# Layer 1's input rows stored in sorted order for the first half of a two-layer graph kernel

## The diff under test

h2 of sorted tiles 0 to 15 is written to `table1` by plain DMAs of the SyncE queue in sorted order, tile s to rows 128 s to 128 s + 127; tiles 16 to 31 are scattered by GpSimd in node order as before. As both groups' ranges of rows hold the same nodes as before, `table1` has a row for every node, but a node of the first group now has its sorted position as its row number. Each `table0` row grows by two columns (512 + 16 + 2 = 530 floats), one of which holds the node's row number in `table1`; VectorE copies it for each gathered neighbour into `idx_all` in place of the node number. For nodes of the first group ScalarE's queue writes these numbers in one strided DMA of 2048 four-byte elements, once their ranks are known; the other nodes' numbers come with their row. The pairs of layer 1 get theirs from the per-node records, with a second gathered record. Semaphores that these stores share with earlier loads count further. The core of the diff:

```diff
@@ -22,7 +22,8 @@
 SEGP = SEGW + 8
 SLOTS = 16
 BUFS = 4
-ROW = D + 2 * HEADS
+M = D + 2 * HEADS
+ROW = M + 2
 NPAIR = 10000
 PP = 125
 PCOL = NPAIR // PP
...
@@ -40,7 +41,7 @@
 CAPS = tuple(SORTED_CAPS[PLACE.index(i)] for i in range(GT))
 NCLASS = SLOTS + 1
 RECW = SLOTS + 1
-NATW = SLOTS + 2
+NATW = SLOTS + 3
 QUAD = 4
 QUADS = TILES // QUAD
...
@@ -914,7 +920,7 @@
                 if t == 3:
                     sp.dma_start(b4_row[:], b4.partition_broadcast(P)).then_inc(weights1_in, 16)
                 if t == 2:
-                    sp.wait_ge(dummy_made, 3)
+                    sp.wait_ge(dummy_made, 5)
                     sp.dma_start(table0_rows[TILES], dummy).then_inc(dummy_stored, 16)
                 if t == 26:
                     load_records(0)
...
@@ -935,11 +941,16 @@
                              ).then_inc(score_zeroed, 16)
             sp.wait_ge(score_zeroed, 16 * 8)
             sp.dma_start(bk_row[:], bk.partition_broadcast(P)).then_inc(late_in, 16)
-            for s in range(AWAY):
-                sp.wait_ge(x2_ready, s + 1)
-                if s >= BUFS:
-                    sp.wait_ge(x2_stored[s % BUFS], 16 * (FRONT_USES + s // BUFS))
-                sp.dma_start(x2_rows[s], x_row(s)).then_inc(x2_stored[s % BUFS], 16)
+            for i in range(GT + QUAD):
+                if i < AWAY:
+                    sp.wait_ge(x2_ready, i + 1)
+                    if i >= BUFS:
+                        sp.wait_ge(x2_stored[i % BUFS], 16 * (FRONT_USES + i // BUFS))
+                    sp.dma_start(x2_rows[i], x_row(i)).then_inc(x2_stored[i % BUFS], 16)
+                if i >= QUAD:
+                    s = i - QUAD
+                    sp.wait_ge(h2_made, s + 1)
+                    sp.dma_start(table1_rows[s], h2_sb[s % QUAD]).then_inc(h2_stored_first[s % QUAD], 16)
             sp.wait_ge(x2_ready, TILES)
             sp.dma_start(bq_row[:], bq.partition_broadcast(P)).then_inc(late_in, 16)
             sp.wait_ge(w1_summed, 2 * QUADS)
...
@@ -1074,16 +1085,16 @@
                 if s == 15:
                     pool.wait_ge(hit_idx_ready, 1)
                     pool.wait_ge(nat_stored, 16)
-                    g.indirect_dma_start(hit_nat[:], None, nat_dram,
-                                         bass.IndirectOffsetOnAxis(ap=hit_sub[:, 0:1], axis=0),
-                                         bounds_check=N - 1, oob_is_err=False).then_inc(hit_in, 16)
-                if s >= 18:
-                    scatter_h2(s - 18)
-            for s in range(TILES - 18, TILES):
+                    for rows, idx in ((hit_nat, hit_sub), (hit_nat_obj, hit_obj)):
+                        g.indirect_dma_start(rows[:], None, nat_dram, bass.IndirectOffsetOnAxis(ap=idx[:, 0:1], axis=0),
+                                             bounds_check=N - 1, oob_is_err=False).then_inc(hit_in, 16)
+            for s in range(GT, TILES):
                 scatter_h2(s)
 
             for n in range(QUAD):
-                pool.wait_ge(h2_stored[n], 16 * QUADS)
+                pool.wait_ge(h2_stored_first[n], H2_BASE + 16 * (GT // QUAD))
+                pool.wait_ge(h2_stored[n], 16 * ((TILES - GT) // QUAD))
+            pool.wait_ge(hit_idx_ready, 2)
             for n, idx in enumerate((hit_sub, hit_obj)):
                 g.indirect_dma_start(hit_h[n], None, table1, bass.IndirectOffsetOnAxis(ap=idx[:, 0:1], axis=0),
                                      bounds_check=N - 1, oob_is_err=False).then_inc(hit_in, 16)
...
@@ -1138,8 +1149,11 @@
                 if t >= 2:
                     act.wait_ge(wh_stored[u], 16 * (t // 2))
                 s.copy(wh_row[u][:, 0:D], bank[2 + u][:]).then_inc(wh_copied, 1)
-                s.copy(wh_row[u][:, D:ROW], bank[4 + u][:, 0:2 * HEADS]).then_inc(wh_copied, 1)
-                act.wait_ge(wh_copied, 2 * t + 2)
+                s.copy(wh_row[u][:, D:M], bank[4 + u][:, 0:2 * HEADS]).then_inc(wh_copied, 1)
+                if t == 0:
+                    act.wait_ge(dummy_made, 5)
+                s.copy(wh_row[u][:, M:M + 1], node[:, t, SLOTS:SLOTS + 1]).then_inc(wh_copied, 1)
+                act.wait_ge(wh_copied, 3 * t + 3)
                 act.dma_start(table0_rows[t], wh_row[u]).then_inc(wh_stored[u], 16)
 
             def spread(t):
...
@@ -1185,6 +1199,13 @@
                 turn_copy(t)
                 if t >= 1:
                     copy_table(t - 1)
+                if t == 26:
+                    for u in both:
+                        act.wait_ge(wh_stored[u], 16 * 12)
+                    act.wait_ge(rank_ready, 1)
+                    act.dma_start(table0[0:GN, :].rearrange("(t p) c -> p t c", p=P)[:, :, M:M + 1],
+                                  node[:, 0:GT, SLOTS + 2:SLOTS + 3], allow_slow_non_contiguous=True
+                                  ).then_inc(dummy_stored, 16)
             copy_table(TILES - 1)
 
             def probabilities(t):
...
@@ -1228,8 +1249,10 @@
 
             def layer1_input(t):
                 act.wait_ge(ln2_ready, t // QUAD + 1)
-                if t >= QUAD:
-                    act.wait_ge(h2_stored[t % QUAD], 16 * (t // QUAD))
+                if QUAD <= t < GT + QUAD:
+                    act.wait_ge(h2_stored_first[t % QUAD], H2_BASE + 16 * (t // QUAD))
+                elif t >= GT + QUAD:
+                    act.wait_ge(h2_stored[t % QUAD], 16 * ((t - GT) // QUAD))
                 s.activation(h2_sb[t % QUAD], x_row(t), ACT.Relu, bias=ln2_shift[:, t:t + 1],
                              scale=ln2_scale[:, t:t + 1]).then_inc(h2_made, 1)
...
@@ -1524,6 +1548,11 @@
                     dve.wait_ge(consts_made, N_CONSTS)
                     seq(v.tensor_scalar(node[:, :, SLOTS], self_key[:], -1.0, None, ALU.add))
                     link(v.tensor_scalar(pad_key[:], self_key[:, 0:1], float(N), None, ALU.add))
+                    dve.wait_ge(dummy_made, 3)
+                    v.tensor_scalar(dummy[:, M:M + 1], pad_key[:], -1.0, None, ALU.add).then_inc(dummy_made, 1)
+                    seq(v.tensor_scalar(node[:, :, SLOTS + 2], self_key[:], -1.0, None, ALU.add))
+                    link(v.memset(wh_row[0][:, M:ROW], 0.0))
+                    v.memset(wh_row[1][:, M:ROW], 0.0).then_inc(dummy_made, 1)
                     dve.wait_ge(weights0_in, 48)
                     for n in both:
                         for half in both:
...
@@ -1570,6 +1599,9 @@
                 link(v.tensor_scalar(place_end, rank_hi, -2.0, float(2 * GT - 2), ALU.mult, ALU.add))
                 link(v.tensor_scalar(place, rank_hi, 2.0, 1.0, ALU.mult, ALU.add))
                 link(v.tensor_tensor(place, place, place_end, ALU.min))
+                if n == 0:
+                    link(v.scalar_tensor_tensor(out=node[:, group(0), SLOTS + 2], in0=place, scalar=float(P), in1=rank_lo,
+                                                op0=ALU.mult, op1=ALU.add))
                 position = node[:, group(n), SLOTS + 1]
                 link(v.scalar_tensor_tensor(out=position, in0=rank_lo, scalar=float(GT), in1=place,
                                             op0=ALU.mult, op1=ALU.add))
...
@@ -1605,7 +1637,8 @@
                 e, lrelu = score_e[0][:, 0:k1, :], score_e[1][:, 0:k1, :]
                 dve.wait_ge(gath_in[t % GSEMS], gathered(t))
                 link(v.tensor_tensor(e, ring[:, at:at + k1, D:D + HEADS],
-                                     ring[:, own, D + HEADS:ROW].unsqueeze(1).to_broadcast([P, k1, HEADS]), ALU.add))
+                                     ring[:, own, D + HEADS:M].unsqueeze(1).to_broadcast([P, k1, HEADS]), ALU.add))
+                seq(v.tensor_copy(idx_all[:, t, 0:caps(t)], ring[:, at:own, M]))
                 link(v.scalar_tensor_tensor(out=lrelu, in0=e, scalar=ALPHA, in1=e, op0=ALU.mult, op1=ALU.max))
                 link(v.tensor_reduce(row_max[:], lrelu.rearrange("p k h -> p h k"), X_AXIS, ALU.max))
                 v.tensor_tensor(e, lrelu, row_max[:].unsqueeze(1).to_broadcast([P, k1, HEADS]), ALU.subtract
...
@@ -1711,7 +1744,9 @@
                 v.tensor_copy(flag_f[:, 7:8], flag_f[:, 6:7]).then_inc(node_ready, 1)
 
             def hits_target():
-                dve.wait_ge(hit_in, 16)
+                dve.wait_ge(hit_in, 32)
+                seq(v.tensor_copy(hit_sub[:], hit_nat[:, SLOTS + 2:SLOTS + 3]))
+                seq(v.tensor_copy(hit_obj[:], hit_nat_obj[:, SLOTS + 2:SLOTS + 3]))
                 link(v.scalar_tensor_tensor(out=hit_e[:, 0:SLOTS], in0=hit_nat[:, 0:SLOTS], scalar=hit_obj1[:, 0:1],
                                             in1=iota[:, 1:SLOTS + 1], op0=ALU.is_equal, op1=ALU.mult))
                 link(v.tensor_reduce(hit_slot[:], hit_e[:, 0:SLOTS], X_AXIS, ALU.add))
```

More of the change, by code:

```diff
@@ L299, in gnn_kernel @@
         hit_nat = sb("hit_nat", [P, NATW])
+        hit_nat_obj = sb("hit_nat_obj", [P, NATW])
         hit_att = sb("hit_att", [P, HEADS])
@@ L411, in gnn_kernel @@
         h2_made = sem("h2_made")
+        h2_stored_first = x_in
+        H2_BASE = 16 * (TILES // BUFS)
```

(22 more changed lines are left out.)

## What the kernel has to compute

```python
h = relu(layernorm(x))                              # layer 0
Wh = einsum('nf,hfd->hnd', h, W)                    # 8 heads of 64
e = leaky_relu((Wh @ a1)[:, :, None] + (Wh @ a2)[:, None, :], 0.2)
att = softmax(where(adj > 0, e, NEG))
enc = elu(att @ Wh), heads side by side
x = x + W4(relu(W3(relu(W2(relu(W1 enc + b1)) + b2)) + b3)) + b4
h = relu(layernorm(x))                              # layer 1
scores = zeros; scores[sub, obj] = (q[sub] * k[obj]).sum(-1) / 8   # 10000 pairs, kept where adj > 0
scores[~adj] = -inf; scores[i, i] = 1e-7
x = x + softmax(scores).sum(heads) / 8 @ h
```

## The kernel as it stood

| what | us |
|---|---|
| median of 3 runs (913.63 to 916.48) | 913.93 |
| profiled execution, its time | 915.72 |
| profiled execution, its span | 913.4 |
| TensorE busy | 603.1 (66%) |
| VectorE busy | 591.6 (65%) |
| GpSimd busy | 582.5 (64%) |
| ScalarE busy | 284.7 (31%) |
| 188 layer-0 gathers, GpSimd busy / idle before them | 188.4 / 57.3 |
| 156 layer-1 gathers, GpSimd busy / idle before them | 157.7 / 47.6 |
| 32 scatters of h2, GpSimd busy / idle before them | 31.7 / 43.1 |

### One profiled run, no edit

One profiled execution on the slowest core, in us unless ns is written; L12 is line 12 of the kernel. 1 busy time (PEld: TensorE's weight loads), 2 busy tenths in 40 slices (PEclk: granted clock), 3 DMA queues, 4 the chain that ended last, 5 costly groups with the idle time before them and its releaser, 6 DMA issues. The chain is left out here.

```text
span 913.4 us, 8352 instructions
## 1 busy us (share of the span) xinstructions
PE 603.1 (66%) x2112; PEld 330.3 (36%) x2112; DVE 591.6 (65%) x1575; ACT 284.7 (31%) x590; POOL 582.5 (64%) x571
## 2 busy tenths in 40 slices
PE   2888873967721437898498787881384786729673
PEld 2544441534411434554265454430131332214231
DVE  4589999799995747997778877860270434522421
ACT  4575554545510102234144343442020111110110
POOL 7878760060277777777777777234647777777772
PEclk9899896989975778999699899995686978969887
DMA  9999999979988958788777777225534667755562
GB/s 283 330 350 344 346 347 396 353 263 384 368 258 248 165 165 252 209 244 230 218 239 227 211 201 207 94 80 200 172 91 121 193 213 243 227 180 174 177 186 92
DMA packets 100837, 211.88 MB, mean 232 GB/s; under 512 B 24120, under 2 KB 25909, under 8 KB 100786
## 3 DMA queue, kind: packets, MB, share of 16 engines
q0 software_dynamic: 39008, 110.48, 41.8%
q1 hardware_dynamic: 57170, 92.18, 30.4%
q10 hardware_dynamic: 4608, 8.65, 2.6%
HBM read 187.04 MB, written 31.52 MB: 239 GB/s over the span
## 5 line engine op out<-in xcount | busy, mean ns | idle before, releaser
L1050 POOL DMA_INDIRECT arena<-table,idx_all x188 | 188.4, 1002 | 57.3 <-issue 56.7
L1429 PE MATMUL bank<-arena 128*128 128x512 f32 x312 | 163.7, 686 | 90.3 <-DMA arena<-table,idx_all 73.6
L1096 POOL DMA_INDIRECT arena<-table,idx_all x156 | 157.7, 1011 | 47.6 <-issue 45.7
L1510 DVE FIND_INDEX8 arena<-ones,arena 128x8 uint32<-128x520 f32 x256 | 177.4, 694 | 0.0
L1312 PE MATMUL bank<-arena 128*128 128x512 f32 x256 | 129.8, 654 | 36.4 <-ACT arena L1133 36.4
L1429 PEld LDWEIGHTS bank<-arena 128*128 128x128 f32 x312 | 67.0, 220 | 186.9 <-issue 158.6
L1353 PE MATMUL bank<-ident,arena 128*128 128x128 f32 x752 | 94.9, 286 | 53.5 <-DVE arena L1623 53.5
L1006 POOL DMA_INDIRECT pair_adj<-in_adj_dram,pair_idx x80 | 102.1, 1276 | 25.6 <-issue 24.7
L1353 PEld LDWEIGHTS bank<-ident,arena 128*128 128x128 f32 x752 | 89.3, 149 | 73.1 <-DVE arena L1623 66.4
L1806 DVE TENSOR_TENSOR bank<-bank,x_all 128x512 f32<-128x512 f32 x32 | 22.3, 696 | 132.1 <-PE bank L1429 132.0
L1623 DVE TENSOR_TENSOR arena<-arena,bank 128x2048 f32<-128x2048 f32 (+8 forms) x32 | 105.2, 3287 | 1.1
(11 more groups left out here) (212 smaller groups left out, 806.4 us busy)
## 6 DMA issues: line engine op xcount, KB each, us to landing
arena<-in_adj_dram SPq DMA_DIRECT2D x31, 2048.0 KB, 15.5
table<-arena ACTq DMA_DIRECT2D x32, 264.0 KB, 6.2
x_all<-in_x_dram SPq DMA_DIRECT2D x32, 256.0 KB, 11.9
arena<-table,idx_all POOLq DMA_INDIRECT x344, 3.8
x_dram<-x_all SPq DMA_DIRECT2D x12, 256.0 KB, 3.6
x_all<-x_dram SPq DMA_DIRECT2D x12, 256.0 KB, 3.8
arena<-in_adj_dram SPq DMA_DIRECT2D x2, 1024.0 KB, 8.9
score_dram<-zeros SPq DMA_DIRECT2D x8, 256.0 KB, 5.9
```

The lines of the kernel that those rows point to most:

```text
L1050: g.indirect_dma_start(ring[:, at + k, :], None, table0, bass.IndirectOffsetOnAxis(ap=idx_all[:, s, column:column + 1], axis=0), bounds_ch ...
L1096: g.indirect_dma_start(ring[:, RING1[j] + k, 0:D], None, table1, bass.IndirectOffsetOnAxis(ap=idx_all[:, t, k:k + 1], axis=0), bounds_chec ...
L1429: last = mm(bank[j % 4][:], edge_diag[j % 2][:, k, :], ring[:, RING1[j] + k, 0:D], start=(k == 0), stop=(k == caps(t) - 1))
L1510: found_at = v.max_index(found[u][:, g, :], ones8[:], adj_sb[b][:, g, :])
```

## On the chip

Run time went down by 1.6%.

The changed kernel takes 902.0 us (median of 4, 899.21 to 902.19) against 915.2 us (median of 4, 913.63 to 916.74) for the kernel before on the same chip: ratio 0.9844, 95% interval 0.9826 to 0.9861, 13 us faster.

The account below looks back on a forecast made before the run. GpSimd's back-to-back indirect transfers were taken to bound the kernel where the change acts. 913.9 - 17.0 + 1.3 + 1 + 2 = 901.2 us; predicted 901 us, range 893 to 911.

Parts of the forecast that it names:

- Counting only the slots ahead of the last gather: GpSimd, layer 0: thirteen of sixteen removed scatters stand between gathers, 1.31 us each, 17.0 us off; three others fall in a wait.
- the second record gather: GpSimd: an added transfer that gives back 1.3 us.
- VectorE's copies: VectorE: one copy of about 0.2 us per tile, hidden by idle time except in the first tiles, costing 1 us.
- The front's 2 us: Before the first gather: a further ScalarE copy per tile and the strided write of 2048 four-byte pieces, estimated at 2 us.
- The drain: Behind the last layer-0 gather, to the last scatter: MLP of the last tiles, keeps its 54 us.
- The way to the other side: Layer-0 gathers: DMA engines become the limit, front delayed 10 us, end about 918 us; slower by over 0.3%: chance 0.10.

Follow-up runs that it names:

- the stores alone: Kernel before plus only SyncE's direct stores of h2 tiles 0 to 15, without index columns; layer 1 gathers other rows: 900.25 us, ratio 0.9827.
- the columns alone: Changed kernel with all 32 h2 tiles scattered by GpSimd in node order again, the index columns otherwise kept: 921.26 us, ratio 1.0050.

## Afterwards

### Why the prediction was right, and where its parts were off

- **Main cause.** In layer 0 GpSimd issues one indirect transfer after another, each 1.00 us with 0.30 us between, and before the change it waits for nobody. Thirteen of the scatters taken away stood ahead of the last gather; without them the first-to-last gather stretch went from 302.9 to 287.5 us and the kernel from 915.2 to 902.0 us. Putting 13 transfers of only 9.7 KB back in their places brought it to 918.83 us (916.21 us for the kernel before beside it), while seven such transfers behind the last gather left it at 902.3 us. So the gain is GpSimd's issue time ahead of the last gather. GpSimd's transfers from the first to the last gather number 233 before, 221 in the changed kernel, 234 with the 13 small ones and 220 with the stores alone; each of these stretches, less the one wait told below, is 1.30 to 1.31 us for each transfer. The Trainium skill, in DMA: Bandwidth & Descriptors, section SWDGE vs HWDGE vs iDMA, says that a core of GpSimd computes the descriptors of its DMAs in software while those of the sync and scalar queues are made in hardware, and that plain transfers should go to the latter. The traces agree as to the price and do not show the how: the 16 stores that became plain cost SyncE a median of 332 ns each, where a scatter between the gathers took GpSimd 1.01 us.

- **Counting only the slots ahead of the last gather** (13 and not all 16) held. In GpSimd's groups of the changed kernel between 266.9 and 556 us the gathers still have nearly all their idle time as "issue", and there are two record gathers:

```profile
L1061 POOL DMA_INDIRECT arena<-table,idx_all x188 | 187.9, 1000 | 58.3 <-issue 55.8 <-PE bank L1376 1.8 <-ACT arena L1256 0.3
...
L1089 POOL DMA_INDIRECT hit_nat<-nat_dram,hit_sub x1 | 1.0, 997 | 0.3 <-issue 0.3
L1089 POOL DMA_INDIRECT hit_nat_obj<-nat_dram,hit_obj x1 | 1.0, 997 | 0.3 <-issue 0.3
```

- **The sum.** The prediction had -17.0 for the slots, +1.3 for the second record gather, +1 for VectorE's copies, +2 in front: 12.7 us less. Measured is 13.2 us less. The slots and the record gather came nearly as said: 302.9 - 17.0 + 1.3 = 287.2 us against 287.5 measured. Two misses hide in that agreement: a new wait of 0.94 us (below), and 13 scatters that were worth 17.6 us (302.9 - 287.5 + 0.94 + 1.3) or 1.36 us each, not 1.31, as the gather right behind a scatter took 1.02 us and not 1.00. That the whole sum came within 0.5 us is in part luck: the 3 us for the front and for VectorE stand in no stage as such, while the changed trace lost 0.8 us in front and 1.5 us behind the last layer-0 gather, sizes by which the other traces differ as well (the first layer-0 gather goes at 264.9 to 269.3 us, and the layer-1 gathers stretch over 256.4 to 260.1 us).

- **The front's 2 us**, the largest term that came out wrong, were put on the strided write of 2048 four-byte pieces and a further ScalarE copy. The write took 18.0 us to land, and cost nothing on the path: from the first record scatter to the first layer-0 gather it is 78.7 us in both traces. The 0.8 us that the front lost in this trace are there at the first record scatter (187.5 and 188.3 us), 32 us before the write is issued at 220.4 us. Most of them come from the first 26 us: from the end of the small matmuls that fold the attention vectors into the weights to the first layer-0 gather it is 240.3 us before and 240.5 after. And they are not a fixed price: the kernel with seven transfers behind the last gather has the same front and its first gather at 266.3 us, against 266.2 us before.

- **VectorE's copies**, put at 1 us for the first tiles, took a median of 170 ns each; no stage shows 1 us for them. Between 266 and 560 us of the changed kernel VectorE still stood 41.2 us waiting for gathered data, more than all 32 of them take.

- **A new wait that the prediction did not have.** Gathered rows land in a ring of 37 columns, which TensorE frees tile by tile. Before, GpSimd came to a certain gather 2.2 us after TensorE had freed its columns, behind the first three scatters. Without these scatters it comes too early: the gap before this gather is 1.24 us in the changed kernel, 0.94 more than the usual 0.30, and 3.02 us (2.72 more) with the stores alone. With the 13 small transfers put back no gather waits, so they added 16.2 us and not 13 x 1.30 = 16.9. The wait also takes in the second record gather: with the stores alone GpSimd is 1.3 us earlier there and only waits longer. So the stores alone, in a kernel whose layer 1 gathers other rows of the same size, took 900.25 us (ratio 0.9827), not the 898 us that the slots alone would give. "A slot is worth its full price" holds only while GpSimd has no other wait ahead.

- **The drain** was put at 54 us and kept: from the last gather's issue to the last scatter's it is 59.0 us before and 59.5 after (54 us is counted from the landing of its data at about 574 us). It is the MLP of the last tiles, and GpSimd's scatters of tiles 16 to 31 fit in it.

- **The way to the other side**, the same bytes in less time making the DMA engines the limit, did not come: their share rose only to 0.83, and the median time to landing of all gathers of both layers from 3.8 to 3.9 us. The 918 us given for this way had no sum behind it. The kernel before, then the changed one:

```profile
arena<-table,idx_all POOLq DMA_INDIRECT x344, 3.8
```

```profile
arena<-table,idx_all POOLq DMA_INDIRECT x344, 3.9
table<-arena SPq DMA_DIRECT2D x16, 256.0 KB, 4.1
...
table<-arena,idx_all POOLq DMA_INDIRECT x16, 2.8
...
table<-node ACTq DMA_DIRECT2D x1, 8.0 KB, 18.0
```

### What to carry to other kernels

When GpSimd issues indirect transfers without waiting, its time is their number times the slot (1.3 us here, for 9.7 KB as for 256 KB): look for transfers on it that can become plain ones on another queue, even if indices have to be carried along to make them plain. Count only those that stand ahead of the last transfer that others need; the ones behind it may sit in a wait, where seven more cost nothing. Before adding up slots, look for the next thing that GpSimd would have to wait for once it is earlier, here ring columns held by a tile with 16 of them, since it takes back part of the gain.

### What the runs showed beyond that

The front runs at one of two paces near its start. The 32 small matmuls that fold the attention vectors into the weights, in the changed kernel and then in the kernel before (duration min/median/max in ns):

```profile
L1324 PE MATMUL bank<-a_block,x_all x32: 367/374/375, 19.5 to 26.1; 128*128 128x16 f32 x32
```

```profile
L1301 PE MATMUL bank<-a_block,x_all x32: 255/263/376, 20.9 to 25.5; 128*128 128x16 f32 x32
```

That is 7.0 against 5.0 us for the 32. Every trace has 239.9 to 240.5 us from their end to the first layer-0 gather, but for 241.2 us with the columns alone, where the first gather waited 0.8 us; so what these matmuls lose goes on to everything behind them. In the changed kernel's trace 1.4 of the 2.0 us are made up by an earlier start (19.5 against 20.9 us). The slow pace is also in the kernels with 13 added transfers and with the columns alone, the fast one in those with seven transfers behind and with the stores alone. As the changed kernel and the one with seven added transfers have the same code in front, that code does not explain it.

The windows of the kernel before, and then one of the changed kernel, have the granted clock in the third column from the end:

```profile
20.90:23.00 2.10, 2.08 (x19) 2.10 (x19) 0.00 (x0) 0.00 (x0) 1.75 (x2) 1.00 1.12 336
24.00:25.90 1.90, 1.90 (x9) 1.79 (x9) 0.78 (x3) 0.00 (x0) 1.49 (x2) 0.50 1.08 340
```

```profile
21.00:23.00 2.00, 2.00 (x11) 2.00 (x11) 0.00 (x0) 0.00 (x0) 1.63 (x2) 1.00 1.10 344
```

In the fast case TensorE runs 19 of them in 2.1 us at 1.00 (2.4 GHz), and then, when the granted clock has fallen to 0.50 (1.2 GHz), 9 in 1.9 us. In the slow case it runs 11 in 2.0 us, close to the pace at 0.50, while the profile shows 1.00 over the whole fold. So the clock that the profile shows does not explain the slow case; whether the record of the clock or something else is behind it is open. It is a reason not to read a 2 us difference in front off one trace.
